# Decoder block on one core: softmax probabilities split in SBUF and transposed by DMA, values six tiles behind the scores

**Profiler page.** The page is one execution under the profiler, slowest core; times in us unless marked ns, Lnnn a source line. Parts: engine busy times, 40 slices in busy tenths (PEclk is TensorE's granted clock), DMA queues, the critical chain, the costliest instruction groups (busy, mean ns, idle before and its releaser), DMA issues. The chain is left out here.

```text
span 2417.2 us, 48487 instructions
## 1 busy us (share of the span) xinstructions
PE 2125.0 (88%) x17162; PEld 1268.5 (52%) x17163; DVE 1381.6 (57%) x2926; ACT 1012.5 (42%) x2024; POOL 571.9 (24%) x500
## 2 busy tenths in 40 slices
PE   4789898899899798988887719999999989999997
PEld 2556566556566566566565404444444445555553
DVE  4788778788788787787785552233222133333332
ACT  3766666556565565566564222111111122222221
POOL 2421020020110200201102037665200124444443
PEclk9999999999999899999998759999999999999999
DMA  4010010200200200102002091333211145444443
GB/s 169 2 39 2 20 72 2 92 2 2 91 2 2 92 2 33 60 2 74 1 1 73 1 177 57 88 124 127 81 44 43 52 118 88 87 87 87 87 87 57
DMA packets 81510, 140.49 MB, mean 58 GB/s; under 512 B 29625, under 2 KB 29625, under 8 KB 79265
## 3 DMA queue, kind: packets, MB, share of 16 engines
q1 hardware_dynamic: 59600, 86.37, 11.5%
q0 software_dynamic: 21712, 51.46, 10.5%
HBM read 84.98 MB, written 52.83 MB: 57 GB/s over the span
## 5 line engine op out<-in xcount | busy, mean ns | idle before, releaser
L524 ACT ACTIVATE probs<-score_bank,neg_max 128x128 f32<-128x128 f32 (+3 forms) x512 | 269.9, 527 | 146.9 <-DVE neg_max L661 142.3
L461 ACT ACTIVATE probsT<-probsT_bank 128x128 f16<-128x128 f32 (+3 forms) x512 | 224.2, 438 | 153.0 <-PE probsT_bank L840 151.0
L667 DVE TENSOR_TENSOR probsT<-probsT_bank,probsT 128x128 f16<-128x128 f32 (+3 forms) x512 | 248.2, 485 | 45.3 <-ACT probsT L461 41.2
L661 DVE TENSOR_REDUCE neg_max<-score_bank 128x1 f32<-128x128 f32 (+3 forms) x512 | 243.4, 477 | 39.9 <-PE score_bank L833 35.1
L402 POOL TENSOR_SCALAR rstd<-moments 128x4 f32<-128x4 f32 x24 | 6.4, 268 | 985.9 <-DVE moments L562 985.5
L840 PE MATMUL probsT_bank<-ident,probs 128*128 128x128 f32 x1280 | 232.3, 280 | 5.8 <-ACT probs L524 5.7
L1274 PE MATMUL ffn_bank<-experts,w 128*128 128x512 f16 x512 | 195.0, 381 | 34.2 <-PEq L999 34.2
L1518 PE MATMUL ffn_bank<-experts,w 128*128 x576 | 218.9, 380 | 4.4 <-DVE w L1457 2.8
L1519 PE MATMUL ffn_bank<-experts,w 128*128 x576 | 218.9, 380 | 0.0
L1520 PE MATMUL ffn_bank<-experts,w 128*128 x576 | 218.9, 380 | 0.0
L831 PE MATMUL score_bank<-latents,left 128*128 128x128 f16 (+3 forms) x512 | 155.9, 305 | 49.9 <-ACT probs L524 33.1
(11 more groups left out here) (278 smaller groups left out, 5389.1 us busy)
## 6 DMA issues: line engine op xcount, KB each, us to landing
experts<-in_ew POOLq DMA_DIRECT2D x13, 1024.0 KB, 5.8
x_in<-in_x SPq DMA_DIRECT2D x8, 1024.0 KB, 5.6
x_res<-in_x SPq DMA_DIRECT2D x8, 1024.0 KB, 7.9
x<-x_res SPq DMA_DIRECT2D x8, 1024.0 KB, 4.3
xn<-xn SPq DMA_DIRECT2D x8, 1024.0 KB, 4.4
xn_transposed<-xT SPq DMA_DIRECT2D x8, 1024.0 KB, 4.3
experts<-xn_transposed SPq DMA_DIRECT2D x8, 1024.0 KB, 5.0
experts<-x SPq DMA_DIRECT2D x8, 1024.0 KB, 5.6
```

What stands on the lines that cost most here:

```text
L461: return nc.scalar.activation(out, in_, ACT.Copy, scale=scale)
L524: nc.scalar.activation(probs[:, k % TT, 0:n], score_bank[k % 2][:, 0:n], ACT.Exp, bias=neg_max[:, k % STEPS:k % STEPS + 1], scale=1.0).the ...
L661: nc.vector.tensor_reduce(neg_max[:, k % STEPS:k % STEPS + 1], score_bank[k % 2][:, 0:n], AX_X, ALU.max, negate=True).then_inc(max_done, 1)
L667: nc.vector.tensor_tensor(probsT[:, j % 4, 1, 0:n], probsT_bank[j % 2][:, 0:n], probsT[:, j % 4, 0, 0:n], ALU.subtract).then_inc(pT_low, 1)
```

**Starting point.**

| what | value |
|---|---|
| median of 3 runs | 2427.29 us (2426.38 to 2428.32) |
| profiled execution: span | 2417.2 us |
| whole span: PE, DVE, ACT, POOL busy | 2125.0, 1381.6, 1012.5, 571.9 us |
| 200 to 800 us (600 us of the heads): PE, DVE, ACT, POOL busy | 532.49, 487.77, 362.93, 55.24 us |
| the same stretch: granted TensorE clock, DMA share | 0.98, 0.09 |
| 1340 to 1480 us (end of the first stage): PE busy, clock | 70.28 us, 0.67 |

**Reference program.**

```python
def _L0_attn_ref(hidden_states, basis_w, core, head_residual, v_w, v_b, o_w, o_b):
    N_HEAD, LATENT_RANK = 16, 64
    ...
    latent = jnp.einsum('btc,rc->btr', hidden_states, basis_w)
    head_mats = core_sym[None] / float(H) + centered
    lt = jnp.einsum('btr,hrs->bhts', latent, head_mats)
    att = jnp.einsum('bhts,bus->bhtu', lt, latent) * (1.0 / math.sqrt(R))
    att = jnp.where(causal[None, None], att, jnp.float32(-jnp.inf))
    att = jax.nn.softmax(att, axis=-1)
    v = (hidden_states @ v_w.T + v_b).reshape(B, T, H, head_dim).transpose(0, 2, 1, 3)
    y = (att @ v).transpose(0, 2, 1, 3).reshape(B, T, C)
    return y @ o_w.T + o_b
...
x = x + _L0_attn_ref(_layernorm(x, axis=-1), ...)
x = x + _L0_xattn_ref(_layernorm(x, axis=-1), ctx_1024, ctx_1024, ...)
x = x + _L0_ffn_ref(_layernorm(x, axis=-1), ...)
```

**Change tried.** The two PSUM banks for transposed probabilities go, and give a third score bank and a second bank for the head's result. ScalarE takes the exponential twice from PSUM, once into fp32 and once into fp16. GpSimd subtracts the fp16 one from the fp32 one for the low half. SyncE transposes both halves of a tile with one DMA, SBUF to SBUF. The values stand six tiles behind the scores, and the last six tiles of a batch are done in the next turn. Loads and stores move from SyncE's list to ScalarE's, GpSimd's work on norms and weights is put at fixed steps between the splits, and the tables of the jobs are rearranged.

```diff
+LAG = 6
+FIRST_BLOCK = (0, 1, 3, 6)
+HEAD_BLOCKS = 10
+BANKS = 3
...
 REST_STEPS = {
-    "yT": (2, 2, 3, 3),
-    "o": (5, 5, 6, 9),
-    "ctxT": (8,),
-    "k": (9,),
-    "cv": (10,),
+    "ctxT": (2,),
+    "k": (4,),
+    "cv": (6,),
+    "yT": (8, 8, 9, 9),
+    "o": (11, 11, 12, 12),
...
-        probs = sb("probs", [P, TT, T], F32)
-        probsT = sb("probsT", [P, 4, 2, T], F16)
+        probs = sb("probs", [P, HEAD_BLOCKS, P], F32)
+        probs16 = sb("probs16", [P, 2, 2 * HEAD_BLOCKS, P], F16)
+        probsT = sb("probsT", [P, 2, 2 * HEAD_BLOCKS, P], F16)
...
+                def transpose_probs(t, j):
+                    if not (isinstance(t.b, int) and t.b * (H * TT) + j < STEPS):
+                        wait_apart(sp, y_ready, t.g + j - (STEPS - 1), sp_waits)
+                    wait_apart(sp, probs_low, t.g + j + 1, sp_waits)
+                    parity, at, n = blocks_of(j)
+                    sp.dma_start_transpose(probsT[:, parity, at:at + 2 * n],
+                                           probs16[:, parity, at:at + 2 * n].rearrange("p n t -> p (n t)")
+                                           ).then_inc(pT_loaded[j % STEPS], 16)
...
+                def split_probs(t, j):
+                    pool.wait_ge(exp_done, (t.g + j + 1) * 2)
+                    nc.gpsimd.tensor_tensor(low_of(probs16, j), probs_of(j), high_of(probs16, j), ALU.subtract).then_inc(probs_low, 1)
...
-                def probs_high(t, j):
-                    n = (j % TT + 1) * P
-                    act.wait_ge(pT_ready, t.g + j + 1)
-                    if j >= 4:
-                        act.wait_ge(y_ready, t.g + j - 3)
-                    copy_high(probsT[:, j % 4, 0, 0:n], probsT_bank[j % 2][:, 0:n]).then_inc(pT_high, 1)
-
                 def exp_tile(t, k):
                     n = (k % TT + 1) * P
+                    src, bias = score_bank[k % BANKS][:, 0:n], neg_max[:, k % STEPS:k % STEPS + 1]
                     act.wait_ge(max_done, t.g + k + 1)
-                    nc.scalar.activation(probs[:, k % TT, 0:n], score_bank[k % 2][:, 0:n], ACT.Exp,
-                                         bias=neg_max[:, k % STEPS:k % STEPS + 1], scale=1.0).then_inc(exp_done, 1)
+                    wait(act, probs_low, t.g + k - 3)
+                    nc.scalar.activation(probs_of(k).rearrange("p n t -> p (n t)"), src, ACT.Exp, bias=bias, scale=1.0).then_inc(exp_done, 1)
+                    wait(act, pT_loaded[k % STEPS], loads_before(t.b, k))
+                    nc.scalar.activation(high_of(probs16, k).rearrange("p n t -> p (n t)"), src, ACT.Exp, bias=bias, scale=1.0).then_inc(exp_done, 1)
...
-                def probs_low(t, j):
-                    n = (j % TT + 1) * P
-                    dve.wait_ge(pT_high, t.g + j + 1)
-                    nc.vector.tensor_tensor(probsT[:, j % 4, 1, 0:n], probsT_bank[j % 2][:, 0:n], probsT[:, j % 4, 0, 0:n],
-                                            ALU.subtract).then_inc(pT_low, 1)
...
-                def transpose_tile(t, j):
-                    tile = j % TT
-                    pe.wait_ge(exp_done, t.g + j + 1)
-                    wait(pe, pT_low, t.g + (j - 1 if j >= 2 else 0))
-                    for u in range(tile + 1):
-                        last = nc.tensor.transpose(probsT_bank[j % 2][:, u * P:u * P + P], probs[:, tile, u * P:u * P + P], ident[:])
-                    last.then_inc(pT_ready, 1)
...
+                def values_tile(t, j):
+
+                    tile, h = j % TT, j // TT
+                    values = t.values if j >= 0 else t.last_values
+                    pe.wait_ge(pT_loaded[j % STEPS], loads_before(t.b, j) + 16)
+                    if tile == 0:
+                        wait(pe, y_normed, t.b * H + h - 1)
...
                 def body(t):
...
-                    for k in range(H * TT + 4):
-                        if t.heads and k < H * TT:
+                    for k in range(H * TT):
+                        values = t.heads if k >= LAG else t.rest
+                        if k == 0 and values:
+                            values_tile(t, k - LAG)
+                        if t.heads:
                             score_tile(t, k)
-                        if t.heads and 2 <= k < H * TT + 2:
-                            transpose_tile(t, k - 2)
                         for j in t.steps.get(k, []):
                             job(t, *j)
-                        if t.heads and k >= 4 and k % TT != 0:
-                            if k % TT == 1:
-                                values_tile(t, k - 5)
-                            values_tile(t, k - 4)
+                        if k > 0 and values:
+                            values_tile(t, k - LAG)
```

More of the change, by code:

```diff
@@ L49 @@
 REST_STEPS = {
-    "yT": (2, 2, 3, 3),
-    "o": (5, 5, 6, 9),
-    "ctxT": (8,),
-    "k": (9,),
-    "cv": (10,),
[L55 to L63, removed]
+    "ctxT": (2,),
[3 more added lines that the diff above has]
+    "o": (11, 11, 12, 12),
+    "x2T": (16, 16, 17, 17),
+    "q": (19, 20, 21, 22),
+    "cs": (23, 23, 24, 25, 26, 27, 29, 30, 33, 33, 35, 35, 39, 39, 40, 41),
+    "cpT": (27, 28, 29, 30, 32, 32, 34, 35, 38, 38, 40, 42, 44, 44, 45, 46),
+    "cy": (29, 32, 34, 37, 40, 43, 46, 49),
+    "y2T": (51, 52, 52, 52),
+    "xo": (54, 54, 55, 55),
+    "x3T": (60, 60, 61, 61),
+    "logits": (63,)}
 AHEAD_STEPS = {
-    "x1T": (14, 18, 19, 20),
-    "latent": (23,),
-    "v": (28, 34, 40, 47),
+    "x1T": (18, 18, 19, 20),
+    "latent": (24,),
+    "v": (28, 36, 42, 48),
     "left": (61,)}
@@ L77 @@
 START_JOBS = [("x1T", c) for c in range(KT)] + [("latent", 0), ("v", 0), ("left", 0), ("v", 1), ("v", 2), ("v", 3)]
-K_LOW_STEP, XN2_STEP, XN3_STEP = 11, 11, 58
+K_LOW_STEP, XN2_STEP, XN3_STEP = 6, 15, 58
+LOADS_STEP, X2_STORE_STEP, XN_STORE_STEP = 1, 57, 60
+RES_BIAS_STEPS, X1_BIAS_STEPS, NORMALISE_STEPS = (7, 8, 9, 10), (20, 21, 22, 23), (12, 13, 14, 16)
+LN2_SCALE_STEP, LN3_SCALE_STEP, LN1_SCALE_STEP = 14, 57, 11
 LN1_STEPS = (7, 8, 9, 10)
@@ L231, in build_attention @@
         c_sums = sb("c_sums", [P, 2, H], F32)
-        score_bank = [keep.enter_context(nc.psum_tensor(f"score_bank{i}", [P, 512], F32)) for i in range(2)]
-        probsT_bank = [keep.enter_context(nc.psum_tensor(f"probsT_bank{i}", [P, 512], F32)) for i in range(2)]
-        y_bank = keep.enter_context(nc.psum_tensor("y_bank", [P, 512], F32))
+        score_bank = [keep.enter_context(nc.psum_tensor(f"score_bank{i}", [P, 512], F32)) for i in range(BANKS)]
+        y_bank = [keep.enter_context(nc.psum_tensor(f"y_bank{i}", [P, 512], F32)) for i in range(2)]
         job_bank = [keep.enter_context(nc.psum_tensor(f"job_bank{i}", [P, 512], F32)) for i in range(3)]
@@ L250, in build_attention @@
         scores_ready, max_done, exp_done = sem("scores_ready"), sem("max_done"), sem("exp_done")
-        pT_ready, pT_high, pT_low = sem("pT_ready"), sem("pT_high"), sem("pT_low")
+        probs_low = sem("probs_low")
+        pT_loaded = [sem(f"pT_loaded{n}") for n in range(STEPS)]
+        sp_waits = sem("sp_waits")
         y_ready, sums_done, y_normed = sem("y_ready"), sem("sums_done"), sem("y_normed")
@@ L304, in __init__ @@
                 self.next_latent, self.next_values = latents[:, 1 - parity], values_of[:, 1 - parity]
+                self.last_values = self.next_values
                 self.steps = jobs_of(heads, rest, ahead)
@@ L356, in build_attention, with blocks_of, probs_of, high_of @@
         start = Start()
+        def blocks_of(j):
+            tile, h = j % TT, j // TT
+            return h % 2, 2 * FIRST_BLOCK[tile], tile + 1
+        def probs_of(j):
+            tile = j % TT
+            return probs[:, FIRST_BLOCK[tile]:FIRST_BLOCK[tile] + tile + 1]
+        def high_of(buffer, j):
+            parity, at, n = blocks_of(j)
+            return buffer[:, parity, at:at + n]
+        def low_of(buffer, j):
+            parity, at, n = blocks_of(j)
+            return buffer[:, parity, at + n:at + 2 * n]
+        def loads_before(b, j):
+            return (b * (H * TT // STEPS) + j // STEPS) * 16
         with nc.Block() as block:
@@ L408, in scale_of, with normalise_input @@
                     nc.gpsimd.tensor_scalar(shift[:, n], shift[:, n], -1.0, 0.0, ALU.mult, ALU.add).then_inc(ln_scale[n], 1)
[L410 to L415, removed]
+                def normalise_input(i, tile):
+                    if tile == 0:
+                        wait_apart(pool, ln_scale[0], i + 1, pool_waits)
+                    nc.gpsimd.tensor_scalar(x_in[:, tile], x_in[:, tile], rstd[:, 0, tile:tile + 1], shift[:, 0, tile:tile + 1],
+                                            ALU.mult, ALU.add).then_inc(ln_done[0], 1)
                 scale_of(0, 0)
-                normalise_input(0)
+                for tile in range(TT):
+                    normalise_input(0, tile)
                 pool.wait_ge(bias_loaded, 16 * 6)
@@ L434, in body @@
                 def body(t):
                     b = t.b
```

(79 more changed lines are left out.)

63 lines of the change are left out of this document (29 added, 34 removed).

**Predicted.** The prediction took TensorE as the limit, busy 532 of 600 us: 2427 - 147 (transposes) + 15 (first batch) - 15 (idle time given back) = 2280 us, between 2215 and 2440 us.

**Outcome.** The kernel now needs 4.4% more time.

The changed kernel took 2531.53 us (median of 4 runs, 2527.70 to 2536.76) against 2426.84 us for the kernel before: a ratio of 1.0435, 95% interval 1.0423 to 1.0448. It is 105 us slower, outside the range of the prediction and on its other side. The profiled execution spans 2525.9 us against 2417.2.

A forecast was written before the change was run, and what follows sets the result against it.

The forecast's parts named there:

- All of it on the engine that sets the pace: TensorE in the attention stage: removing 1280 fp32 transposes, 0.115 us each, takes 147 us off the kernel.
- The third score bank and the longer lag should give back idle time.: TensorE in the attention stage: they give back about 15 us of its 68 us of idle time per 600.
- The transposing DMA: Transposes of probabilities: a head's 640 KB takes 3.5 us of 9 us; two times slower than a plain copy may fit.
- the strongest way to a slower kernel: Transposing queue slower than TensorE needs: 11.5 us per head, kernel about 2600 us; chance of any slowdown over 0.2%: 0.23.
- ScalarE's 46 us: ScalarE in attention: a 527 ns exponential replaces a 438 ns copy, 46 us more in all, at some 70% busy.
- GpSimd's splits: GpSimd in attention: 512 subtractions, 0.64 us for a mean tile of 320, in all 330 us, which it has free.
- up to 15 us lost: First batch: GpSimd's 6 us of weight splitting per matrix stand between tiles and ScalarE waits, up to 15 us lost.

**Why the prediction was wrong.**

**The main cause, which it left out.** The change is slower because of the new order of jobs and loads, not because of the transposing DMA. With nothing but the new tables of jobs, and the transposes still on TensorE, the kernel before took 2540.04 us, 4.6% more than its 2424.9. The lag across batches moves the projection of the finished batch from step 2 of the next turn to step 8; the context's jobs were pulled ahead of it to step 2, and norm, q, scores and values of the cross-attention were packed into fewer steps. In the changed kernel a full turn takes 176.6 us, not 164.3. Of these 12.3 us, 10.2 are lost in steps 0 to 3, where TensorE waits 9.6 us for the context's load, and 5.4 in steps 20 to 32, where the cross-attention's jobs stand closer; 3.3 come back elsewhere. In the kernel before with the new tables, steps 20 to 32 lose 6.5 us in the same way, so that part comes of the tables.

The stall for the context has several sources. Its job is early (a stall of 27.8 us from 160 to 1280 us with the new tables alone, 66.9 in the changed kernel). Its load stands behind 2 MB: put ahead of them in the changed kernel, the stall was 25.2 us and the kernel took 2488.83 us, 1.4% less. And the loads moved to ScalarE's list, which issues them about 4 us later in a turn than SyncE does with the same tables; with the context's load first in SyncE's list, in the kernel before with the new tables, a full turn had no stall for it over 0.6 us. Leaving the transposing DMA out brought the stall from 66.9 to 54.5 us.

The prediction named neither the tables nor the loads in its sum. It had them in the diff: "yT" going from (2, 2, 3, 3) to (8, 8, 9, 9), and the context wanted one step after a load that is issued behind 2 MB.

**"All of it on the engine that sets the pace": the step that failed.** The prediction read TensorE's 532 of 600 us busy as the pace and took off 147 us for 1280 transposes, 0.115 us each. With 762 of the 1280 transposes taken from the kernel before and nothing else changed, 88 us by that price, the time did not move (ratio 1.0005, 0.9994 to 1.0016). TensorE's list held waits of 0.5 to 3 us for VectorE and ScalarE all along a turn, and the shorter list only made them longer, 7.3 us in a turn of the 11 us taken out. It also ran 7.7 us more of a turn at the lower clock, which would account for the rest; that part is argued, not shown by a run. In the changed kernel, where VectorE has 248 us less to do as well, 1280 idle transposes put back cost 49 us of their 147. So the size was wrong by a factor of three at best. A stage with one engine at 89% and another at 81%, tied by waits in every step, is not bound by the first alone.

**"The third score bank and the longer lag should give back idle time."** The prediction took 15 us off for it. The opposite came: TensorE's idle time in a turn went from 18.7 to 41.0 us. Waits of scores for the exponential did fall a little, from 13.0 to 10.2 us in 1120; this was never the wait that mattered.

**The transposing DMA.** The prediction took it to fit, and the strongest way to a slower kernel to be a queue that passes tiles too slowly. It does fit: a transfer landed in 2.6 us (median), and leaving all of them out gave back 27 us, 1.1%. So the kernel was slower by none of the mechanism that was named for it. The Trainium skill, page "VectorE: DVE Perf Modes", section "The three transpose paths", gives 1309 ns for a 128x128 bf16 block by DMA. No run here moved one block alone; in the changed kernel fp16 transfers of 2 such blocks landed in 2.3 us in the median and those of 8 in 2.8 us.

**The smaller terms.** ScalarE's 46 us were right (270.6 for 224.2). GpSimd's splits took 404.4 us, not 330: 128x512 took 1.16 us, where a quarter of the 4.08 us for 2048 columns is 1.02, and small ones cost more than their share. For the first batch the prediction had up to 15 us lost: its 64 tiles took 114.7 us, not 104.7, with TensorE waiting 27.4 us for transposes that stood behind GpSimd's 6 us of weight splits.

**The clock.** The granted clock of the stretch fell from 0.98 to 0.89. In the changed kernel it fell in every turn at the 5.1 us wait for the second norm and at the 3.6 us wait for the third, and it was already at 0.5 from 513.4 us when the 8.75 us stall for the context began at 518.9. The Trainium skill, page "TensorE: Matmul & The Clock Gate", Part 1, says the gate has two states set by how busy the array has been, 1.2 and 2.4 GHz; every record here is at one of them. By that rule filling the stalls should lift the clock. With idle products put into TensorE's list at the waits for the context and the two norms it rose to 0.95, and the time fell by 10 us only (2522.47 us): what the waits were for came no earlier.

**The sum, as far as the runs carry it.** New tables +4.6% in the kernel before; TensorE's shorter list -2.0%; transposing DMA +1.1%: +3.7% of the measured 4.35%. The first batch's 10 us are 0.4% more, part of them counted in the DMA's share. That this comes near may be luck. The terms were measured in two kernels whose waits differ, with a context stall more than twice as long in the changed one, and they need not add up. The second exponential, the move of the loads to ScalarE's list and GpSimd's fixed steps were not run by themselves.

**What to carry to other kernels.**

A busy share near 90% is not proof that removed work comes off the time: take the work out of the old kernel alone first, in any way that leaves the waits in place. When a change delays one result, here by a lag across batches, price the tables that must move with it; moving jobs between steps cost 112 us here, while the transposes that left TensorE's list were worth 49 us. Before a consumer is pulled ahead, look at where its load stands in its queue and when its engine comes to issue it: putting 154 KB ahead of 2 MB was worth 33 us. Time the same step in both traces: that shows in which steps of a turn a loss lies, where busy shares and sums of waits do not.

**What the runs showed of the hardware.**

- A DMA transpose of fp16 from SBUF to SBUF, 128 rows by 256 to 1024 columns, landed in 2.3 us at the least, 2.6 in the median and 12.1 at the most; all that took over 6 us were issued near the start of a turn, beside 2 MB of loads. 92 GB/s moved in the stretch from 160 to 1280 us with them and 32 without.
- Lowering TensorE's load lowered its clock although no new long stall came: with 762 fewer transposes in the kernel before, the longest wait for another engine went from 3.1 to 3.7 us and the mean granted clock from 160 to 1280 us fell from 0.98 to 0.95, and 1280 idle ones put into the changed kernel raised it from 0.89 to 0.93.
- A higher clock was worth little in a stage tied by waits: with idle products in TensorE's stalls, 0.89 to 0.95 brought 0.4%.
